# Two Python-unrolled layers, and top-k one station earlier, in a two-layer gated attention kernel

**Profiler page.** How to read it: one execution, slowest core, us unless ns; L and a number is a source line. 1 busy time by engine, 2 the same in 40 slices (tenths; PEclk the granted TensorE clock), 3 DMA queues, 4 the chain that set the end, 5 groups by cost and what they waited for, 6 DMA issues and landing times. The chain is left out here.

```text
span 3067.8 us, 48586 instructions
## 1 busy us (share of the span) xinstructions
PE 2617.4 (85%) x15456; PEld 1477.3 (48%) x15456; DVE 1787.8 (58%) x4630; ACT 1523.8 (50%) x4179; POOL 768.8 (25%) x980
## 2 busy tenths in 40 slices
PE   3799999999999899993388988979889798997988
PEld 1545455454545364541255464544645446454453
DVE  4667585867576676742465464644636556365462
ACT  2556474646464655652654353534535335353452
POOL 1808071534435170800010100201002010020100
PEclk8699999999999999996599999999999999999999
DMA  2040313222130404044200000000000000000000
GB/s 82 1 124 19 111 46 97 60 72 85 43 114 18 126 13 137 15 131 149 73 1 18 15 3 17 15 19 15 6 14 15 19 15 15 5 15 19 15 1 14
DMA packets 67040, 135.68 MB, mean 44 GB/s; under 512 B 8137, under 2 KB 9161, under 8 KB 64688
## 3 DMA queue, kind: packets, MB, share of 16 engines
q1 hardware_dynamic: 62032, 123.23, 12.6%
q10 hardware_dynamic: 4224, 8.39, 0.7%
q0 software_dynamic: 480, 0.34, 0.1%
HBM read 106.77 MB, written 16.78 MB: 40 GB/s over the span
## 5 line engine op out<-in xcount | busy, mean ns | idle before, releaser
L321 POOL TENSOR_SCALAR ex<-sc,top 128x120 f32<-128x120 f32 x512 | 359.0, 717 | 362.7 <-DVE top L766 326.3
L415 ACT ACTIVATE ex<-ex,nb 128x120 f32<-128x120 f32 x512 | 195.7, 383 | 77.1 <-POOL ex L325 75.0
L1210 POOL TENSOR_TENSOR l_rstd<-l_vare,l_half 128x1 f32<-128x1 f32 x64 | 41.1, 642 | 650.3 <-DVE l_vare L1647 650.3
L482 PE MATMUL bM<-w2xh,hxh 128*128 128x512 f16 x512 | 200.3, 391 | 0.0
L483 PE MATMUL bM<-w2xl,hxh 128*128 128x512 f16 x512 | 199.7, 390 | 0.0
L484 PE MATMUL bM<-w2xh,hxl 128*128 128x512 f16 x512 | 198.7, 388 | 0.0
L1350 ACT ACTIVATE l_ex<-l_sc,l_nb 128x120 f32<-128x120 f32 x512 | 195.6, 383 | 4.1
L325 POOL TENSOR_TENSOR ex<-ex,sc 128x480 f32<-128x480 f32 x128 | 155.8, 1217 | 10.7
L1318 ACT ACTIVATE l_qkth<-l_bT 128x512 f16<-128x512 f32 x128 | 76.4, 597 | 144.2 <-PE l_bT L1529 144.2
L403 ACT ACTIVATE sc<-bS 128x480 f32<-128x480 f32 x128 | 72.7, 568 | 130.5 <-PE bS L484 130.2
L561 PE MATMUL bP<-ident,ex 128*120 128x128 f32 x512 | 85.9, 295 | 59.3 <-ACT ex L415 29.7
(11 more groups left out here) (432 smaller groups left out, 7913.5 us busy)
## 6 DMA issues: line engine op xcount, KB each, us to landing
w1r<-w SPq DMA_DIRECT2D x128, 256.0 KB, 2.7
w2r<-w SPq DMA_DIRECT2D x128, 256.0 KB, 2.7
xin<-x SPq DMA_DIRECT2D x8, 1024.0 KB, 5.8
xb<-xr SPq DMA_DIRECT2D x8, 1024.0 KB, 4.9
mid<-xb ACTq DMA_DIRECT2D x8, 1024.0 KB, 4.8
l_xin<-mid SPq DMA_DIRECT2D x8, 1024.0 KB, 5.7
out<-l_xo SPq DMA_DIRECT2D x8, 1024.0 KB, 4.2
l_xo<-L_ffn_w_fc SPq DMA_DIRECT2D x2, 1024.0 KB, 6.3
```

The costliest lines, as they stand in the source:

```text
L321: ins = nc.gpsimd.tensor_scalar(ex[i % 2][:, j, :], sc[i % NSC][:, j, :], top2[i % NSC][:, j, TOP - 9:TOP - 8], LOWEST, ALU.is_lt, ALU.mult)
L415: ins = nc.scalar.activation(ex[i % 2][:, j, :], ex[i % 2][:, j, :], ACT.Exp, bias=nb[:, i % 2, j:j + 1], scale=EXP0, accum_out=rsum[:, i ...
L482: mm(out, lhs(0), rhs(0), start=(k == 0), stop=False)
```

**Starting point.**

| what | value |
|---|---|
| median of 3 runs | 3081.18 us (3070.37 to 3081.5) |
| the profiled execution | 3069.56 us, span 3067.8 us, mean granted clock 0.939 |
| TensorE busy | 2617.4 us (85%) |
| VectorE busy | 1787.8 us (58%) |
| ScalarE busy | 1523.8 us (50%) |
| GpSimd busy | 768.8 us (25%) |
| SyncE, DMA | 135.68 MB, mean 44 GB/s |
| instruction queues (q8, q14) | 2.46 and 1.26 MB |
| "issue" on the chain that ended last | 8% of the span |

**Computes.**

```python
x = x + tanh(g_xattn[0]) * L0_xattn(layernorm(x), ctx, ctx, ...)  # 16 heads; per query only the top 12 of 120 scores
x = x + tanh(g_ffn[0])   * L0_ffn(layernorm(x), w1, b1, w2, b2)   # expert e works on sequence e: 512 -> 2048 -> 512, gelu
x = x + tanh(g_xattn[1]) * L1_xattn(layernorm(x), ctx, seg, ...)  # 16 heads, low-rank q and kv, rotary part, window mask
x = x + tanh(g_ffn[1])   * L1_ffn(layernorm(x), ...)              # ternary weights, relu squared, low-rank side path

# inside L0_xattn
rel = einsum('bhqd,bhkd->bhqk', q, k) * scale
threshold = top_k(rel, 12)[0][..., -1:]
attn = softmax(where(rel < threshold, -inf, rel), axis=-1)
```

**Patch.**

`Fori` becomes a Python `for` in both layers, so that the turns are straight code. `LAG` goes from 3 to 4: scores start at station 12 (before 13), top-k at 13 (before 14); cuts still start at REAR = 15. `NSC`, the number of score buffers, goes from 5 to 6. The context tile `cx` of layer 0 has no buffer of its own any more: it is `w2r[0]`, one of the two buffers through which w2 arrives, so the next context is loaded after the last w2 tile of that buffer has been split, and the first w2 load of a turn waits for the context's transposes. The gates and their tanh share a tile.

```diff
-LAG = 3
+LAG = 4
 FIRST = NM - LAG
 TOPK_AT = FIRST + 1
 REAR = NM - 1
...
-NSC = 5
+NSC = 6
...
-        gates = sb("gates", [P, 4])
-        gt = sb("gt", [P, 4])
+        gates = gt = sb("gates", [P, 4])
...
-        cx = sb("cx", [P, D])
...
         w2r = [sb(f"w2r{i}", [P, D]) for i in range(2)]
+        cx = w2r[0]
...
             turn(0, None, 1)
-            with eng.Fori(0, B - 2) as c:
+            for c in range(B - 2):
                 turn(c + 1, c, c + 2)
...
-                if nxt is not None:
-                    hold(cxt_ps, b, 1)
-                    sp.dma_start(cx[0:KEYS, :], io["ctx_1024"][nxt]).then_inc(ld_c, 16)
                 if c is not None:
                     for m in range(2, NM + W2_LAG + 1):
...
                             hold(w2_lo, c, max(i - 1, 0))
+                            if i == 0 and b is not None:
+                                hold(cxt_ps, b, 1)
                             sp.dma_start(w2r[i % 2][:], io["w2"][c, i]).then_inc(ld_w2[i % 2], 16)
...
+                if nxt is not None:
+                    hold(cxt_ps, b, 1)
+                    if c is not None:
+                        hold(w2_lo, c, NM - 1)
+                    sp.dma_start(cx[0:KEYS, :], io["ctx_1024"][nxt]).then_inc(ld_c, 16)
...
             turn(0, None)
-            with eng.Fori(0, B - 1) as c:
+            for c in range(B - 1):
                 turn(c + 1, c)
...
-            with sp.Fori(0, B - 1) as b:
+            for b in range(B - 1):
                 wait(sp, res1, b, NT)
```

**Predicted.** Where the change acts, TensorE was taken to set the pace. Terms of 39 + 13 + 18 = 70 us off 3081 gave 3011 us; the prediction was 3013 us, 8 times in 10 within 2985 to 3045.

**After the run.** Run time went down by 1.7%.

The changed kernel took 3023.2 us (median of 4 runs, 3022.13 to 3025.45) against 3076.66 us of the kernel before: ratio 0.9828, 95% interval 0.9805 to 0.9852, so 53 us faster, or 1.7%.

A forecast was written before the change was run, and what follows sets the result against it.

The forecast's parts named there:

- Back edges of layer 1: Layer 1 loop ends: straight code removes about 5 us of each TensorE wait plus 1.5 us half-clock work, 6 x 6.5 = 39 us.
- Back edges of layer 0: Layer 0 loop ends: ScalarE's five waits reach TensorE as 12.9 us before w1x1; all 13 us counted as gained.
- Scores and top-k one station earlier: Layer 0 turns: TensorE's 3.7 us wait for the first exponentials shrinks by 2.5 us, 7 x 2.5 = 18 us.
- The context load in the w2 buffer: Layer 0: loads after the buffer's last use and long before station 18 reads it, so costs nothing.
- The way to the other side: Straight code: 5 us refill in each of sixteen turns instead of eleven, top-k wait shifts onto w1: 3095 us; slower 0.03.

**Why the prediction was right, and where it was wrong.**

The main cause of the 53 us is the straight code. With the loops undone and nothing else changed, the kernel took 3015.3 us against 3076.6 us, a gain of 61 us; with scores and top-k one station earlier, the context in the w2 buffer, and the loops kept, it took 3079.0 us (ratio 1.0002, interval 0.999 to 1.0013). The forecast of 3013 us, with a range of 2985 to 3045 us, held the measured 3023.2 us, but of its three terms none had the right size, and one was not there. Its chance of 0.91 went to a gain of more than 2%, and the gain was 1.7%. It also stands 2 us above its own sum (3011 us) without a reason given.

- **Back edges of layer 1, forecast 39 us, measured 21.8 us.** The cause was right: TensorE's six waits with no releaser (30.5 us) are gone. Wrong was the addition of 1.5 us of slow clock for each. The granted clock had fallen to half by a wait of 2.8 us that stands ahead of the back edge and that the change leaves alone, and the 5.4 us stall ran inside the slow stretch, where an idle engine loses nothing by it. From the first to the eighth context copy of layer 1 TensorE was idle for 28.0 us less in the changed kernel, but busy for 6.2 us more with the same matmuls: instead of 9 us of slow work saved, 6 us were added. In the changed kernel the clock reads 0.51 and 0.50 over 6 us that now hold matmuls (start to start 0.43 us instead of 0.22 us). From that wait to the first expansion product it takes 7.1 us instead of 11.6 us, 4.4 us less at this back edge (of the 1.0 us missing from the stall's 5.4 us, 0.6 us is a wait for the low half of the transposed tile, l_xtbl, that the stall had covered); the mean over six is 3.6 us. With matmuls put into the 2.8 us wait the clock stayed at 1.00 there, and looped and straight code were 4.6 us apart for each back edge, TensorE being idle for 30.8 us less and busy for 3.2 us more.
- **Back edges of layer 0, forecast 13 us, measured about 25 us.** The step counted only what TensorE waited behind ScalarE's stall (2.6 us per back edge). With straight code alone, the load-to-load time of five turns fell from 165.5 to 160.5 us each, 5.0 us per turn: 2.6 us of wait, and about 2.4 us of work that no longer runs at half clock (58.1 us at half clock in the loop, 34.2 us in straight code; TensorE was busy for 11.6 us less with the same matmuls). So a gain by the clock was missing from this term and did not exist in that of layer 1. Part of it stands away from the stalls, and the turn ahead of the first back edge, which has none, gained 5.7 us as well; why is not shown. Up to layer 1 straight code alone gained 29.3 us. The Trainium skill, page "TensorE: Matmul & The Clock Gate", section "What's actually happening", says that "the default state is throttled, and activity releases the throttle"; the rows agree where the wait was filled, with 1.00 (2.4 GHz) over the turn's end of layer 1 instead of 0.51 and 0.50 (1.2 GHz). Not every wait is followed by a fall: one of 1.6 us has 1.00 behind it in one of these kernels and 0.62 in another.
- **Scores and top-k one station earlier, forecast 18 us gained, measured nothing in the middle turns and 7 to 8 us lost in all.** The step that failed is that a shorter wait on the engine that sets the pace is time gained. In straight code the wait did shrink, from 3.5 us to 0.7 us per turn. The turn stayed at 160.4 us (160.5 us with top-k as before). With VectorE's top-k put ahead of the last low half of w1, TensorE first waited 0.8 us for that. At the second attention step it was 2.8 us ahead all the same; by the last it was 1.8 us ahead, after a wait of 1.1 us for the low half of the attention output; the last 1.7 us went when the clock fell after a wait of 1.6 us that, with top-k as before, no fall follows. The half-clock time of five turns is 34.2 us either way. Turn 0, which has no MLP products beside attention, became 6.0 us longer, with 10 us more at half clock; by the traces layer 1 started 5.2 us later, and 2.4 us more are in layer 1, whose code is the same. With scores and top-k put back alone (context in the w2 buffer and straight code kept) the kernel took 3016.3 us.
- **The context load in the w2 buffer, forecast free, was free**, by the same run. The sixth score buffer was not tried by itself.
- **The way to the other side**, more instruction fetches in straight code, did not come: the instruction queues moved 2.89 MB instead of 3.72 MB, and no such wait of 5 us stands in the turns. The price put on it does not follow from its terms either: five more refills of 5 us on 3081 us make 3106 us, not 3095 us.

Put together by the traces, 45.7 us: straight code gained 29.3 us up to layer 1 (forecast 13 us), the earlier top-k lost 5.2 us of that (forecast 18 us gained), and layer 1 gained 21.8 us (forecast 39 us). The medians are 53 us apart, as the profiled execution of the kernel before lies some 7 us below its median. So overestimates of 17 and 23 us stood against an underestimate of 16 us, and the hit of the range is in part luck: the loops alone would have been forecast at 3029 us and took 3015 us.

**What to carry to other kernels.**

Look for waits without a releaser that come once per loop turn, on every engine: in these turns, whose code is long, they were the back edges, and straight code took them away whole (a loop with a short body was not tried). Price a wait together with the clock around it: a stall inside a stretch that is already at half clock costs less than its length (30.5 us of stall, 21.8 us gained), one that brings the clock down costs more (a wait of 2.8 us: filled with matmuls, the turn's end was 2.4 us shorter). And before counting a shortened wait as gain, follow the engine to the turn's end; a chain started earlier puts its work on another engine ahead of something that is needed too.

**What the runs showed of the hardware that was not expected.**

- A back edge of these long loops stops an engine for 5 to 6.5 us: 30.5 us in six on TensorE, 31.9 us in five on ScalarE, 7.1 us at most, in the looped kernel with the filled wait. That it is the instructions behind it fits the traces: three to five packets of the instruction queues (33 to 49 KB) start in each of the eleven stalls, where their average over the kernel is one in 10 us. No run varied the fetch itself.
- How far turns of equal work scatter differs by layer: in layer 0 looped turns by 4 us (163.0 to 167.4 us) and straight ones by 0.4 us (160.3 to 160.7 us), in layer 1 looped turns by 0.5 us (190.5 to 191.0 us) and straight ones by 3 us (186.1 to 189.3 us).
- The clock's slow stretches can move instead of vanishing. With the 3.5 us wait of each turn taken away by the earlier top-k, five turns of straight code still had 34.2 us at half clock. A wait of 1.6 us at the turn's end is followed by 1.00 in one kernel and by 0.62 and 0.81 in the other: the one that had fallen behind the 3.46 us wait did not fall again here.
